# A fused graph kernel: the transposition of the attention weights moves from TensorE to ScalarE copies and a VectorE 32x32 transposition

## The chip, the cores and the metric

The kernel runs on one core of one Trainium2 chip (the core has TensorE, VectorE, ScalarE, GpSimd and the SyncE queue). The metric is the time of one execution on the device in microseconds, as the median of several runs. Lower is better. In the profile PE is TensorE, PEld its weight loads, DVE is VectorE, ACT is ScalarE, POOL is GpSimd and SPq is SyncE's queue of DMAs.

## The reference

The input is x of shape (128, 64, 512), 128 batches of a graph with 64 nodes and 512 features, and an adjacency matrix adj (64, 64). Two layers are computed, each with a residual and a layer norm over the features:

```python
x = layernorm(x + einsum('bnf,nm->bmf', x, adj * adj) + bias)
h = x
z_l, z_g, v = h @ W_lang.T, h @ W_grav.T, h @ W_V.T
A_l = relu(cosine similarity of the rows of z_l), zero on the diagonal
A_g = exp(-|z_g[n] - z_g[m]|^2 / (2 sigma^2)), zero on the diagonal
K   = w * rownorm(A_l * adj) + (1 - w) * rownorm(A_g * adj)
x   = layernorm(x + (K @ v) @ W_O.T)
```

K is a 64x64 matrix for each batch. TensorE multiplies by the transpose of its stationary operand, so K is needed transposed ahead of the product with the values.

## The kernel before, in words

The 128 batches are worked in 16 groups of 8 batches (512 rows, as four pairs of two batches: a tile [128, 4, 512]). Each group goes through: first layer (mix, add_bias, row_stats, norm_rows), the split of its rows into a high and a low half-precision part (h_high, h_low) and their transposition by DMA, the projections z_l and z_g as eight units (project 0 to 7 and diagonal_blocks, results in PSUM banks; each emptied by p_high(j) on ScalarE and p_low(j) on VectorE), the values (values 0 to 3), gram, symmetrise, spread, and then, in the iteration of the next group, the rest: row sums and factors, ks_sb (the mixed K, single precision, 128 partitions x 256 columns), its transposition, and attend, the product with the values. So in the iteration of group g three groups are in work: `before` (g - 1) is finished, g is projected, `nxt` (g + 1) has its first layer done; `split` (g + 2) has its x scaled and split (x_scaled, x_high, x_low), and `third` (g + 3) its squares summed.

Every engine has a hand-written order, in the function `iteration` of its block; engines wait for each other by semaphores that count groups. Group 0 is a first iteration, groups 1 to 12 are a loop of two groups per pass, groups 13, 14 and 15 are written out; groups 14 and 15 have no `split`, group 15 no `nxt`; `back` finishes group 15.

What the text below speaks of:
- ks_sb comes from sum_sides (DVE, L1166), behind row_factors (cfac, L1158) and scale_rows (L1162).
- kernel_t (PE, L656) transposes ks_sb by eight single-precision products with a unit matrix, into PSUM bank ps_v. It lies between project(6) (L534) and diagonal_blocks of side 1 (L546).
- kt_high (ACT, L873) and kt_low (DVE, L1096) split ps_v into the half-precision kt_hi and kt_lo. attend (PE, L686) needs both. TensorE asks for kt_lo (and for y of `nxt`, p_lo of unit 3 and u_lo) in attend_waits, ahead of the last third of the products of diagonal_blocks.
- p_high(j) (L846) and p_low(j) (L1101) empty the bank of unit j. Bank ps_k belongs to unit 4 and then to values(0) (L580), so values(0) waits for p_low(4); gram (L601) waits for p_low(7).
- x_scaled (L830), x_high (L836), h_high (L840) and x_low (POOL, L1486), h_low (POOL, L1491) prepare the later groups.

ScalarE's order between unit 0 and unit 4 is:

```python
p_high(g, 0); p_high(g, 1)
x_scaled(split, 1); p_high(g, 2)
x_scaled(split, 2); p_high(g, 3)
x_high(split, 1)
h_high(nxt, 0); h_high(nxt, 1)
kt_high(before)
x_high(split, 2)
p_high(g, 4)
```

and VectorE's from ks_sb on is: p_low(0), p_low(1), p_low(2), add_bias(nxt, 2) (L1054), p_low(3), add_bias(nxt, 3), row_stats (L1073), kt_low, row_stats, row_moments, p_low(4), residual 0 (L1174), p_low(5) to p_low(7).

Of the kernel before, what the change touches and what calls it, by code (L numbers as in the profile page):

```python
# [29 lines left out]
P = 128  # L30
# [28 lines left out]
def resnorm_graph_kernel(nc, x, adj, bias, w_lang, w_grav, w_v, w_o, gate, log_sigma, out):  # L59
# [20 lines left out]
    with ctx:  # L80
# [6 lines left out]
        def sem(name):  # L87
            return ctx.enter_context(nc.semaphore(name))
# [23 lines left out]
        a_sb = sb("a_sb", [P, ROWS])  # L112
        c_sb = sb("c_sb", [P, ROWS])
        ks_sb = sb("ks_sb", [P, PAIRS * N])
        kt_hi = sb("kt_hi", [P, PAIRS, N], F16)
        kt_lo = sb("kt_lo", [P, PAIRS, N], F16)

# [178 lines left out]
        deg_ready = sem("deg_ready")  # L296
        scaled_ready = sem("scaled_ready")
        ks_ready = sem("ks_ready")
        kt_done = sem("kt_done")
        kthi_ready = sem("kthi_ready")  # L300
        ktlo_ready = sem("ktlo_ready")
# [159 lines left out]
        def _(pe):  # L461
# [33 lines left out]
                    mm = pe.matmul(at[q * N:(q + 1) * N, :], ones16[:, 0:N], xsum[:, :], start=True, stop=True)  # L495
                mm.then_inc(xnorm_done, 1)

            def project(g, j, first, mixed=None, before=None):

                c, s = j % 4, ("lang", "grav")[j // 4]  # L500
                if j == 0:
                    pe.wait_ge(ht_hi_loaded[g.parity], g.half * 64 + 64)
                    pe.wait_ge(ht_lo_loaded[g.parity], g.half * 64 + 64)
                if first:
                    if j in (0, 4):
                        pe.wait_ge(wt_lo, 1 + j // 4)
                    if j < 3:
                        pe.wait_ge(m_copied, j + 1)
                    if j == 4:
                        pe.wait_ge(norm_copied, 2)  # L510
                elif j < 3:
                    pe.wait_ge(ulo_ready, g.prev().count(4, j + 2))
                if j > 4:
                    pe.wait_ge(plo_ready, g.count(8, j - 4))
                passes = [(k, a, b) for k in range(c + 1, DC)
                          for a, b in ((l_hi, ht_hi), (l_hi, ht_lo), (l_lo, ht_hi))]
                for n, (k, a, b) in enumerate(passes):
                    if n == len(passes) - 1 and j == 2:
                        pe.wait_ge(ht_turned, g.count(64, 64))
                        if first:  # L520
                            pe.wait_ge(l_turned[0], 160)
                            pe.wait_ge(m_copied, DC)
                        else:
                            pe.wait_ge(relu_ready, g.prev().count(1, 1))
                            pe.wait_ge(exp_ready, g.prev().count(1, 1))
                        if mixed:
                            mix_waits(mixed, 1)
                    if n == len(passes) - 1 and j == 6:
                        pe.wait_ge(plo_ready, g.count(8, 3))
                        if first:  # L530
                            pe.wait_ge(l_turned[1], 160)
                        if before:
                            pe.wait_ge(ks_ready, before.count(1, 1))
                    pe.matmul(unit_bank[j][:, :], a[s][:, blk(k, c), :], b[g.parity][:, k, :],  # L534
                              start=(n == 0), stop=False, skip_group_check=True)

# [111 lines left out]
                                   skip_group_check=True)  # L648
                mm.then_inc(spread_done, 1)

            def kernel_t(g):

                for p in range(PAIRS):
                    for q in range(2):
                        half = slice(q * N, (q + 1) * N)
                        mm = pe.matmul(ps_v[half, p * N:(p + 1) * N], ks_sb[half, p * N:(p + 1) * N], eye2[half, :],  # L656
                                       start=True, stop=True, skip_group_check=True)
                mm.then_inc(kt_done, 1)
# [42 lines left out]

            def back(g):
                pe.wait_ge(ks_ready, g.count(1, 1))
                kernel_t(g)
                values(g, 3)
                pe.wait_ge(ktlo_ready, g.count(1, 1))
                pe.wait_ge(ulo_ready, g.count(4, 2))
                attend(g, 0, last_ku_bank, on_residual=(0, 1, 2))
                last_residual(g, 2)
                pe.wait_ge(ulo_ready, g.count(4, 4))  # L710
                attend(g, 1, last_ku_bank, on_residual=(0, 1, 2))

            def iteration(g, has_prev, has_next, has_split, has_square):
                first = not has_prev
                before = g.prev() if has_prev else None
                nxt = g.next() if has_next else None
                split = nxt.next() if has_split else None
                third = split.next() if has_square else None
                if has_next:
                    if first:  # L720
                        mix_waits(nxt, 0)
                    mix(nxt, 0)
                project(g, 0, first)
                if first:
                    pe.wait_ge(sq_summed, 2 + DC)
                    pe.wait_ge(norm_copied, 1)
                    pe.matmul(ps_k[:, 2:2 + DC], ones[:, :], ssq[:, 2:2 + DC], start=True, stop=True).then_inc(norm_done, 1)
                project(g, 1, first)
                project(g, 2, first, mixed=nxt)
                diagonal_blocks(g, 0)  # L730
                if first:
                    pe.wait_ge(xsum_ready, 2)
                    pe.wait_ge(xbase_ready, 1)
                    x_norm(split, x_norm_start)
                if has_next:
                    mix(nxt, 1)
                project(g, 4, first)
                project(g, 5, first)
                project(g, 6, first, before=before)
                if has_prev:  # L740
                    kernel_t(before)
                diagonal_blocks(g, 1, before, nxt)
                if has_prev:
                    attend(before, 0, ku_bank)
                    attend(before, 1, ku_bank)
                if has_next:
                    values(g, 0, first)
                    gram(g, first)
                    values(g, 1)
                    values(g, 2)  # L750
                    if has_square:
                        third_norm(g, third, first)
                    values(g, 3, summed=True)
                    symmetrise(g, first)
                    spread(g, split, third)
                else:
                    last_gram(g)
                    values(g, 0)
                    last_residual(g, 0)
                    last_residual(g, 1)  # L760
                    symmetrise_waits(g)
                    symmetrise(g, first)
                    spread(g)
                    values(g, 1)
                    values(g, 2)
# [54 lines left out]
        def _(act):  # L820
# [42 lines left out]
            def exponent(g):  # L863
# [4 lines left out]
                    exp = act.activation(e_sb[:, at], ps_t[:, at], ACT.Exp, scale=cexp[:, 0:1], bias=exp_bias[:, p:p + 1])  # L868
                exp.then_inc(exp_ready, 1)

            def kt_high(g):
                act.wait_ge(kt_done, g.count(1, 1))
                act.activation(kt_hi[:, :, :], ps_v[:, 0:PAIRS * N].rearrange("p (a n) -> p a n", a=PAIRS),  # L873
                               ACT.Copy).then_inc(kthi_ready, 1)

            def last_normalise(g, p):

# [19 lines left out]
                act.activation(m_hi[:, ks, :], m_f32[:, ks, :], ACT.Copy, scale=up[:, 2:3]).then_inc(wt_hi, 1)  # L897

            def back(g):
                kt_high(g)  # L900
                normalise(g.prev(), 3)
                u_high(g, 3)
                for p in range(3):
                    last_normalise(g, p)

            def iteration(g, has_prev, has_next, has_split, has_square):
# [12 lines left out]
                    x_high(split, 0)  # L919
                p_high(g, 0, first)  # L920
                p_high(g, 1, first)
                if has_split and not first:
                    x_scaled(split, 1)
                p_high(g, 2, first)
                if has_split and not first:
                    x_scaled(split, 2)
                p_high(g, 3, first)
                if first:
                    for p in range(PAIRS):
                        x_scaled(split, p)  # L930
# [2 lines left out]
                if has_next:  # L933
                    h_high(nxt, 0)
                    h_high(nxt, 1)
                if has_prev:
                    kt_high(before)
                if has_split and not first:
                    x_high(split, 2)
                p_high(g, 4, first)  # L940
                if has_square and not first:
# [100 lines left out]
        def _(dve):  # L1042
# [48 lines left out]
                dve.tensor_tensor(u_lo[:, p, :], value_bank[p][:, :], u_hi[:, p, :],  # L1091
                                  ALU.subtract).then_inc(ulo_ready, 1)

            def kt_low(g):
                dve.wait_ge(kthi_ready, g.count(1, 1))
                dve.tensor_tensor(kt_lo[:, :, :], ps_v[:, 0:PAIRS * N].rearrange("p (a n) -> p a n", a=PAIRS),  # L1096
                                  kt_hi[:, :, :], ALU.subtract).then_inc(ktlo_ready, 1)

            def p_low(g, j):
                dve.wait_ge(phi_ready, g.count(8, j + 1))  # L1100
# [125 lines left out]
            def back(g):  # L1226
# [7 lines left out]
                sum_sides(g)  # L1234
                u_low(g, 1)
                u_low(g, 2)
                kt_low(g)
                u_low(g, 3)
                def statistics(p):

# [34 lines left out]
            def iteration(g, has_prev, has_next, has_split, has_square):  # L1275
# [34 lines left out]
                p_low(g, 2)  # L1310
                if has_next:
                    add_bias(nxt, 2)
                p_low(g, 3)
                if has_next:
                    add_bias(nxt, 3)
# [317 lines left out]
```

## Time and profile before

| | |
|---|---|
| median of 3 runs | 541.14 us (540.26 to 541.62) |
| the profiled execution | 541.22 us, of which its span is 539.4 us |
| busy in the span: PE, DVE, ACT, POOL | 97%, 78%, 72%, 47% |
| mean granted TensorE clock | 0.997 |
| one group in the middle of the run | 29.90 us |

The span reaches from the first to the last instruction; some 1.8 us of the execution lie around it. A busy share is an average over all stages. A group of rows in the profile gives the line of the kernel, the engine, the operation, output and inputs by name and shape, and how many there are. Matmuls are pipelined: one lasts 0.38 us in the records and the next starts about 0.22 us after it, so that time on TensorE is read from start to start. The same holds in part for ScalarE and VectorE, whose instructions overlap their neighbours by some 0.1 us.

### The profile page before, as it was taken

How to read it: one execution, taken by the hardware profiler on the slowest of the kernel's cores; microseconds unless marked ns; L12 is line 12 of the kernel's file. 1: busy time of each engine (PE TensorE's matmuls, PEld its weight loads, DVE VectorE, ACT ScalarE, POOL GpSimd, SP SyncE). 2: the span in 40 equal slices, each digit the busy share in tenths (PEclk: the TensorE clock that was granted, in tenths of full speed). 3: DMA queues.
4: the chain of work that ended last, by engine and by line, in shares of the span. 5: the costliest groups of instructions: out<-in, count | busy, mean ns of one | idle time of the engine just before them, and what ended most of it. 6: DMA issues, size and time to landing. Idle time of an engine off the chain costs nothing.

```text
span 539.4 us, 17052 instructions
## 1 busy us (share of the span) xinstructions
PE 524.1 (97%) x6577; PEld 300.2 (56%) x6577; DVE 419.5 (78%) x995; ACT 387.2 (72%) x827; POOL 252.4 (47%) x327
## 2 busy tenths in 40 slices
PE   9998899999999999999999999999999999999994
PEld 7643445646465655655564656556564646556551
DVE  1775759798797969697897969696988979696674
ACT  1677836778777888787887878787888876746463
POOL 0443365646365545647363645556463645424011
PEclk9999999999999999999999999999999999999998
DMA  8964574484756658575646657585746563546204
GB/s 215 284 186 111 120 190 96 128 208 104 212 105 196 144 156 194 165 175 140 188 100 209 122 177 163 165 192 161 174 128 188 109 207 56 153 119 168 79 2 156
DMA packets 100734, 82.85 MB, mean 154 GB/s; under 512 B 73952, under 2 KB 78048, under 8 KB 98656
## 3 DMA queue, kind: packets, MB, share of 16 engines
q1 hardware_dynamic: 100704, 82.44, 59.3%
q8 instruction: 20, 0.33, 0.3%
q14 instruction: 10, 0.08, 0.1%
HBM read 21.27 MB, written 16.78 MB: 71 GB/s over the span
## 4 chain that ended last, share of the span: by engine, by line
PE 78%; DVE 5%; ACT 4%; DMA 4%; POOL 3%; SPq 3%; issue 2%; POOLq 0%; DVEq 0%; ACTq 0%
PE proj L580 20%; PE proj L534 14%; PE ps_k L580 7%; PE ps_t L601 7%; PE proj L546 6%; PE ps_k L534 5%; PE front L484 4%; PE ps_t L636 3%; DMA x_in<-in_x 2%; PE ps_k L546 2%; SPq L376 2%; POOL h_lo L1491 2%; PE front L686 2%; PE ps_v L656 2%; PE ps_t L546 1%
## 5 line engine op out<-in xcount | busy, mean ns | idle before, releaser
L1491 POOL TENSOR_TENSOR h_lo<-y,h_hi 128x512 f16<-128x512 f32 x64 | 75.1, 1194 | 45.0 <-ACT h_hi L840 45.0
L1486 POOL TENSOR_TENSOR x_lo<-x_in,x_hi 128x512 f16<-128x512 f32 x60 | 70.7, 1181 | 53.3 <-ACT x_hi L836 53.1
L580 PE MATMUL proj<-m_hi,ht_lo 128*64 128x512 f16 x384 | 73.4, 379 | 1.0 <-DVE t_sb L1116 1.0
L580 PE MATMUL proj<-m_hi,ht_hi 128*64 128x512 f16 x384 | 73.5, 380 | 0.0
L580 PE MATMUL proj<-m_lo,ht_hi 128*64 128x512 f16 x384 | 73.4, 379 | 0.0
L546 PE MATMUL proj<-ht_turn,l_turn 64*64 64x512 f16 x432 | 70.2, 379 | 0.0
L846 ACT ACTIVATE p_hi<-proj 128x512 f16<-128x512 f32 x96 | 51.5, 594 | 17.8 <-PE proj L546 17.8
L1101 DVE TENSOR_TENSOR p_lo<-proj,p_hi 128x512 f16<-128x512 f32 x96 | 60.2, 682 | 1.7 <-ACT p_hi L846 1.7
L851 ACT ACTIVATE uv<-proj 128x512 f16<-128x512 f32 x48 | 28.7, 597 | 40.6 <-PE proj L580 39.1
L1497 POOL TENSOR_TENSOR ve<-mv,eps_ln 128x2 f32<-128x2 f32 x32 | 7.3, 229 | 105.6 <-DVE mv L1080 105.6
L1091 DVE TENSOR_TENSOR uv<-proj,uv 128x512 f16<-128x512 f32 x48 | 33.1, 689 | 24.5 <-ACT uv L851 24.5
L1054 DVE SCALAR_TENSOR_TENSOR y<-front,xinv,bias_b 128x512 f32<-128x512 f32 x60 | 43.3, 743 | 4.7 <-PE front L484 3.4
L840 ACT ACTIVATE h_hi<-y 128x512 f16<-128x512 f32 x64 | 38.4, 632 | 9.3 <-DVE y L1086 9.0
L830 ACT ACTIVATE x_in<-x_in,xscale 128x512 f32<-128x512 f32 x60 | 43.0, 721 | 2.0 <-POOL xscale L1478 2.0
L890 ACT ACTIVATE o<-o,nmr,rstd 128x512 f32<-128x512 f32 x60 | 44.2, 823 | 0.0
L601 PE MATMUL ps_t<-p_hi,ht_hi 128*64 128x128 f16 x512 | 43.8, 219 | 0.2 <-DVE o L1174 0.2
L601 PE MATMUL ps_t<-p_lo,ht_hi 128*64 128x128 f16 x512 | 43.8, 219 | 0.0
L601 PE MATMUL ps_t<-p_hi,ht_lo 128*64 128x128 f16 x512 | 43.8, 219 | 0.0
L885 ACT ACTIVATE o_square<-o,omean 128x512 bf16<-128x512 f32 x60 | 42.5, 715 | 0.4 <-DVE omean L1182 0.4
L1073 DVE BATCH_NORM_STATS2 stats<-y 128x6 f32<-128x512 f32 x64 | 42.0, 680 | 0.0
L825 ACT ACTIVATE x_square<-x_in 128x512 bf16<-128x512 f32 x60 | 37.3, 633 | 6.0 <-issue 3.7
L534 PE MATMUL proj<-ht_hi,l_lang_lo 128*128 128x512 f16 x96 | 36.4, 379 | 2.1 <-issue 2.1
(275 smaller groups left out, 1662.6 us busy)
## 6 DMA issues: line engine op xcount, KB each, us to landing
x_in<-in_x SPq DMA_DIRECT2D x32, 512.0 KB, 7.2
h<-y SPq DMA_DIRECT2D x16, 1024.0 KB, 5.3
out<-o SPq DMA_DIRECT2D x15, 1024.0 KB, 5.2
ht_turn<-ht_hi SPq DMA_DIRECT2D x16, 192.0 KB, 5.0
ht_turn<-ht_lo SPq DMA_DIRECT2D x16, 192.0 KB, 3.4
ht_turn<-ht_hi SPq DMA_DIRECT2D x16, 128.0 KB, 5.1
ht_turn<-ht_lo SPq DMA_DIRECT2D x16, 128.0 KB, 4.2
w_raw_lang<-in_L_gnn_W_lang SPq DMA_DIRECT2D x4, 256.0 KB, 3.4
```

The costliest lines, as they stand in the source:

```text
L534: pe.matmul(unit_bank[j][:, :], a[s][:, blk(k, c), :], b[g.parity][:, k, :], start=(n == 0), stop=False, skip_group_check=True)
L546: return pe.matmul(unit_bank[4 * side + c][cols, :], w, x, start=start, stop=True, skip_group_check=True)
L580: mm = pe.matmul(value_bank[p][q * N:(q + 1) * N, :], a[g.parity][:, k, rows:rows + N], b[:, k, :], start=(n == 0), stop=(n == len(passes) ...
L601: mm = pe.matmul(ps_t[q * N:(q + 1) * N, p * P:(p + 1) * P], t[g.parity][:, c, b * N:(b + 1) * N], a[:, c, b, :, :].rearrange("p s n -> p ...
L830: act.activation(x_in[g.parity][:, p, :], x_in[g.parity][:, p, :], ACT.Copy, scale=xscale[g.parity][:, 0:1]).then_inc(xscaled_ready, 1)
L846: act.activation(p_hi[:, j % 4, :, j // 4, :], by_batch(unit_bank[j]), ACT.Copy).then_inc(phi_ready, 1)
L885: act.activation(o_square[:, p, :], o[:, p, :], ACT.Square, scale=D ** -0.5, bias=omean[:, p:p + 1], accum_out=ovar[:, p:p + 1]).then_inc( ...
L890: act.activation(o[:, p, :], o[:, p, :], ACT.Identity, scale=rstd2[:, p:p + 1], bias=nmr2[:, p:p + 1]).then_inc(out_ready, 1)
L1054: dve.scalar_tensor_tensor(out=y[:, MIXED[p], :], in0=front[p % 2][:, :], scalar=xinv[g.parity][:, 0:1], in1=bias_b[:, :], op0=ALU.mult, o ...
L1101: dve.tensor_tensor(p_lo[:, j % 4, :, j // 4, :], by_batch(unit_bank[j]), p_hi[:, j % 4, :, j // 4, :], ALU.subtract).then_inc(plo_ready, 1)
L1486: pool.tensor_tensor(x_lo[:, p, :], x_in[g.parity][:, p, :], x_hi[:, p, :], ALU.subtract).then_inc(xlo_ready, 1)
L1491: pool.tensor_tensor(h_lo[:, MIXED[n], :], y[:, MIXED[n], :], h_hi[:, MIXED[n], :], ALU.subtract).then_inc(hlo_ready, 1)
```

## The change

In all groups but the last, K is transposed without TensorE. A 64x64 transposition is made of four 32x32 transpositions in place and an exchange of the two off-diagonal blocks. VectorE's transpose turns every 32x32 block where it lies; the exchange of the blocks across partitions is made ahead of it by ScalarE copies. So: kz_copy (ScalarE) copies the whole ks_sb to kz_sb, kz_swap (ScalarE) overwrites the off-diagonal blocks by four copies of 32 partitions x 128 columns, turned_rows (VectorE) transposes kz_sb to kt_sb by blocks, and kt_high and kt_low read kt_sb in place of ps_v. The last group keeps kernel_t, under the name last_kernel_t. TensorE no longer waits for ks_ready in project(6). ScalarE's order is changed around it: x_scaled(1) and x_scaled(2), which stood between the p_high, now stand behind kt_high, kt_high stands ahead of h_high(0) and h_high(1), and kz_copy and kz_swap stand between p_high(1), (2) and (3). On VectorE turned_rows stands between add_bias(2) and p_low(3).

```diff
@@ tensor: project, iteration
-                        if before:
-                            pe.wait_ge(ks_ready, before.count(1, 1))
...
-                project(g, 6, first, before=before)
-                if has_prev:
-                    kernel_t(before)
+                project(g, 6, first)
                 diagonal_blocks(g, 1, before, nxt)
@@ scalar: new functions
+            def kz_copy(g):
+
+                act.wait_ge(ks_ready, g.count(1, 1))
+                act.activation(kz_sb[:, :], ks_sb[:, :], ACT.Copy).then_inc(kz_ready, 1)
+
+            def kz_swap(g):
+
+                act.wait_ge(kz_ready, g.count(5, 1))
+                halves = [tile[:, :].rearrange("p (a c j) -> p c a j", a=PAIRS, c=2) for tile in (kz_sb, ks_sb)]
+                for q in range(2):
+                    for c in range(2):
+                        rows, others = (slice(q * N + i * 32, q * N + i * 32 + 32) for i in (c, 1 - c))
+                        act.activation(halves[0][rows, 1 - c, :, :], halves[1][others, c, :, :], ACT.Copy).then_inc(kz_ready, 1)
+
             def kt_high(g):
-                act.wait_ge(kt_done, g.count(1, 1))
-                act.activation(kt_hi[:, :, :], ps_v[:, 0:PAIRS * N].rearrange("p (a n) -> p a n", a=PAIRS),
-                               ACT.Copy).then_inc(kthi_ready, 1)
+                act.wait_ge(kt_ready, g.count(1, 1))
+                act.activation(kt_hi[:, :, :], by_slot(kt_sb), ACT.Copy).then_inc(kthi_ready, 1)
@@ scalar: iteration
                 p_high(g, 0, first)
                 p_high(g, 1, first)
+                if has_prev:
+                    kz_copy(before)
+                p_high(g, 2, first)
+                if has_prev:
+                    kz_swap(before)
+                p_high(g, 3, first)
+                if has_prev:
+                    kt_high(before)
                 if has_split and not first:
                     x_scaled(split, 1)
-                p_high(g, 2, first)
-                if has_split and not first:
-                    x_scaled(split, 2)
-                p_high(g, 3, first)
...
                     h_high(nxt, 1)
-                if has_prev:
-                    kt_high(before)
                 if has_split and not first:
+                    x_scaled(split, 2)
                     x_high(split, 2)
                 p_high(g, 4, first)
@@ vector
+            def turned_rows(g):
+
+                dve.wait_ge(kz_ready, g.count(5, 5))
+                dve.transpose(out=kt_sb[:, :], in_=kz_sb[:, :]).then_inc(kt_ready, 1)
+
+            def kt_low(g, rows=kt_sb):
                 dve.wait_ge(kthi_ready, g.count(1, 1))
-                dve.tensor_tensor(kt_lo[:, :, :], ps_v[:, 0:PAIRS * N].rearrange("p (a n) -> p a n", a=PAIRS),
-                                  kt_hi[:, :, :], ALU.subtract).then_inc(ktlo_ready, 1)
+                dve.tensor_tensor(kt_lo[:, :, :], by_slot(rows), kt_hi[:, :, :], ALU.subtract).then_inc(ktlo_ready, 1)
...
                 p_low(g, 2)
                 if has_next:
                     add_bias(nxt, 2)
+                if has_prev:
+                    turned_rows(before)
                 p_low(g, 3)
```

## Rows read from the trace of the kernel before

**Rows 1.** One group's stretch: us, busy us (x instructions) by engine, clock, DMA, GB/s

```profile
338.16:368.06 29.90, 29.90 (x405) 17.28 (x402) 25.43 (x59) 23.79 (x51) 15.90 (x21) 1.00 0.64 162
```

**Rows 2.** Timeline of TensorE, group 10: start, us, instruction; around projections 2 and 6

```profile
351.74 0.38 PE L534 MATMUL proj<-ht_hi,l_lang_lo 128*128 128x512 f16 x1
352.05 0.40 PE L546 MATMUL proj<-ht_hi,l_lang_hi 64*64 64x512 f16 x2
...
358.44 0.38 PE L534 MATMUL proj<-ht_hi,l_grav_lo 128*128 128x512 f16 x1
358.75 0.56 PE L656 MATMUL ps_v<-eye,ks_sb 64*64 64x64 f32 x12
359.10 0.40 PE L546 MATMUL proj<-ht_turn,l_turn 64*64 64x512 f16 x1
```

**Rows 3.** Timeline of TensorE, group 10: attend, values(0), gram

```profile
361.07 0.38 PE L686 MATMUL front<-uv,kt_hi 64*64 64x512 f16 x1
...
362.60 0.41 PE L580 MATMUL ps_k<-m_hi,ht_hi 128*64 128x512 f16 x2
...
365.21 0.22 PE L601 MATMUL ps_t<-p_hi,ht_hi 128*64 128x128 f16 x2
```

**Rows 4.** Timeline of ScalarE, group 10, from p_high(1)'s end to p_high(4)

```profile
354.56 0.72 ACT L830 ACTIVATE x_in<-x_in,xscale 128x512 f32<-128x512 f32 x1
...
356.26 0.60 ACT L846 ACTIVATE p_hi<-ps_t 128x512 f16<-128x512 f32 x1
356.73 0.64 ACT L836 ACTIVATE x_hi<-x_in 128x512 f16<-128x512 f32 x1
357.25 1.16 ACT L840 ACTIVATE h_hi<-y 128x512 f16<-128x512 f32 x2
359.48 0.38 ACT L873 ACTIVATE kt_hi<-ps_v 128x256 f16<-128x256 f32 x1 [1.06 <-PE ps_v L656]
359.76 0.62 ACT L836 ACTIVATE x_hi<-x_in 128x512 f16<-128x512 f32 x1
360.78 0.60 ACT L846 ACTIVATE p_hi<-ps_k 128x512 f16<-128x512 f32 x1 [0.40 <-PE proj L546]
```

**Rows 5.** Timeline of VectorE, group 10, from ks_sb to p_low(4)

```profile
355.54 0.43 DVE L1166 TENSOR_TENSOR ks_sb<-c_sb 128x256 f32<-128x256 f32 x1
355.88 1.88 DVE L1101 TENSOR_TENSOR p_lo<-proj,p_hi 128x512 f16<-128x512 f32 x3
...
358.34 0.68 DVE L1101 TENSOR_TENSOR p_lo<-ps_t,p_hi 128x512 f16<-128x512 f32 x1
...
360.19 0.40 DVE L1096 TENSOR_TENSOR kt_lo<-ps_v,kt_hi 128x256 f16<-128x256 f32 x1
360.52 0.68 DVE L1073 BATCH_NORM_STATS2 stats<-y 128x6 f32<-128x512 f32 x1
...
361.46 0.66 DVE L1101 TENSOR_TENSOR p_lo<-ps_k,p_hi 128x512 f16<-128x512 f32 x1
```

**Rows 6.** Timelines of VectorE and TensorE, group 0: p_low(4) and values(0)

```profile
60.03 0.69 DVE L1101 TENSOR_TENSOR p_lo<-ps_k,p_hi 128x512 f16<-128x512 f32 x1
...
60.77 0.41 PE L580 MATMUL ps_k<-m_hi,ht_hi 128*64 128x512 f16 x2 [1.33 <-DVE p_lo L1101]
```

**Rows 7.** VectorE beside GpSimd: timelines; L1158 by ns min/median/max, first and last start

```profile
352.81 1.16 POOL L1486 TENSOR_TENSOR x_lo<-x_in,x_hi 128x512 f16<-128x512 f32 x1 [0.54 <-ACT x_hi L836]
...
352.89 1.09 DVE L1158 TENSOR_TENSOR cfac<-dinv,rk 128x8 f32<-128x8 f32 x1
...
L1158 DVE TENSOR_TENSOR cfac<-dinv,rk x16: 166/788/1094, 84.1 to 523.4; 128x8 f32<-128x8 f32 x16
...
23.60 2.45 POOL L1491 TENSOR_TENSOR h_lo<-y,h_hi 128x512 f16<-128x512 f32 x2
...
23.61 1.43 DVE L1086 TENSOR_SCALAR y<-y,mv,rstd 128x512 f32<-128x512 f32 x1
```

**Rows 8.** The stretch of group 0's wait, columns as in the first group

```profile
58.00:64.00 6.00, 4.67 (x74) 2.56 (x68) 5.34 (x13) 6.00 (x13) 3.13 (x4) 1.00 0.68 141
```

More of the change, by code:

```diff
@@ L114, in resnorm_graph_kernel @@
         ks_sb = sb("ks_sb", [P, PAIRS * N])
+        kz_sb = sb("kz_sb", [P, PAIRS * N])
+        kt_sb = sb("kt_sb", [P, PAIRS * N])
         kt_hi = sb("kt_hi", [P, PAIRS, N], F16)
@@ L298, in resnorm_graph_kernel @@
         ks_ready = sem("ks_ready")
+        kz_ready = sem("kz_ready")
+        kt_ready = sem("kt_ready")
         kt_done = sem("kt_done")
@@ L496, in x_norm_halves, with project @@
                 mm.then_inc(xnorm_done, 1)
-            def project(g, j, first, mixed=None, before=None):
+            def project(g, j, first, mixed=None):
                 c, s = j % 4, ("lang", "grav")[j // 4]
@@ L649, in spread, with last_kernel_t @@
                 mm.then_inc(spread_done, 1)
-            def kernel_t(g):
+            def last_kernel_t(g):
                 for p in range(PAIRS):
@@ L703, in back @@
                 pe.wait_ge(ks_ready, g.count(1, 1))
-                kernel_t(g)
+                last_kernel_t(g)
                 values(g, 3)
@@ L869, in exponent, with last_kt_high @@
                 exp.then_inc(exp_ready, 1)
-            def kt_high(g):
-                act.wait_ge(kt_done, g.count(1, 1))
-                act.activation(kt_hi[:, :, :], ps_v[:, 0:PAIRS * N].rearrange("p (a n) -> p a n", a=PAIRS),
-                               ACT.Copy).then_inc(kthi_ready, 1)
+            def kz_copy(g):
[8 more added lines that the diff above has]
+                        act.activation(halves[0][rows, 1 - c, :, :], halves[1][others, c, :, :], ACT.Copy).then_inc(kz_ready, 1)
+            def kt_high(g):
+                act.wait_ge(kt_ready, g.count(1, 1))
+                act.activation(kt_hi[:, :, :], by_slot(kt_sb), ACT.Copy).then_inc(kthi_ready, 1)
+            def last_kt_high(g):
+                act.wait_ge(kt_done, 1)
+                act.activation(kt_hi[:, :, :], by_slot(ps_v), ACT.Copy).then_inc(kthi_ready, 1)
             def last_normalise(g, p):
@@ L899, in back @@
             def back(g):
-                kt_high(g)
+                last_kt_high(g)
                 normalise(g.prev(), 3)
@@ L1092, in u_low @@
                                   ALU.subtract).then_inc(ulo_ready, 1)
-            def kt_low(g):
+            def turned_rows(g):
+                dve.wait_ge(kz_ready, g.count(5, 5))
+                dve.transpose(out=kt_sb[:, :], in_=kz_sb[:, :]).then_inc(kt_ready, 1)
+            def kt_low(g, rows=kt_sb):
                 dve.wait_ge(kthi_ready, g.count(1, 1))
-                dve.tensor_tensor(kt_lo[:, :, :], ps_v[:, 0:PAIRS * N].rearrange("p (a n) -> p a n", a=PAIRS),
-                                  kt_hi[:, :, :], ALU.subtract).then_inc(ktlo_ready, 1)
+                dve.tensor_tensor(kt_lo[:, :, :], by_slot(rows), kt_hi[:, :, :], ALU.subtract).then_inc(ktlo_ready, 1)
             def p_low(g, j):
@@ L1236, in back @@
                 u_low(g, 2)
-                kt_low(g)
+                kt_low(g, rows=ps_v)
                 u_low(g, 3)
```

## The prediction

> **What bounds the kernel now.** I read the busy shares of the page first, then the windows cut at equal points of successive groups, then the timelines of TensorE, ScalarE and VectorE through one steady group (group 10, 348 to 378 us), then the waits and the queues of GpSimd and SyncE. The windows show what one group costs: 29.90 us, in which TensorE is busy for all 29.90 us at granted clock 1.00, while ScalarE and VectorE are not full [rows 1]. So in a steady group the order of TensorE's work sets the time, and any microsecond taken out of its stream is worth a microsecond, as long as nobody else arrives late. The timelines are then read for how late the others may be.
>
> What the transpose costs TensorE stands in its timeline [rows 2]. The last product of projection 6 starts at 358.44, the eight transposes of kernel_t (sixteen matmul records, single precision) start at 358.75, and the first 64-wide product of the diagonal blocks at 359.10. At projection 2, where no transpose lies between, the same change from whole-array to 64-wide products takes from 351.74 to 352.05, 0.31 us. Without kernel_t the diagonal blocks would therefore start at 358.44 + 0.31 = 358.75, which is 0.35 us sooner.
>
> How much room the others leave is read from the first consumer behind that point: values(0) waits for p_low(4), the subtraction that empties ps_k, and it starts at 362.60 [rows 3]. p_high(4) on ScalarE starts at 360.78 and p_low(4) on VectorE at 361.46 [rows 4, 5], so it is over at 362.12. How far values(0) follows such a subtraction when it does wait is shown in group 0: the subtraction ends at 60.03 + 0.69 = 60.72 and values(0) starts at 60.77, 0.05 us later, after an idle time of 1.33 us that is put down to it [rows 6]. In group 10 it could have started at 362.17. The room is 0.43 us, and the change wants values(0) at 362.25, which leaves 0.08. This is the place to look at.
>
> **The change, part by part.** Taken from TensorE: 0.35 us in each of 15 groups, at most 5.3 us. Taken from ScalarE's and VectorE's reading of ps_v: nothing, they read as many elements from SBUF. The wait for ks_ready leaves TensorE: it cost nothing, since ks_sb is ready at 355.54 + 0.43 = 355.97 [rows 5], 2.5 us before TensorE asks.
>
> Added to ScalarE: a copy of 256 columns and four of 128 columns on 32 partitions. No row shows them. From SBUF a 512-column copy holds the engine for 0.52 us (356.73 to 357.25); from PSUM 512 columns take 0.47 us (356.26 to 356.73) and 256 take 0.28 us (359.48 to 359.76), so 256 columns are worth 0.19 us [rows 4]. That gives 0.33 us for kz_copy and for the new kt_high and 0.23 us for each swap. A swap is bounded below by nothing and above by the 0.61 us of a 512-column scaling (x_scaled lasts 0.73 and overlaps its neighbour by 0.12, as x_high does: 0.64 long, next start after 0.52); I take 0.23, as it is the same operation.
>
> Added to VectorE: one transposition of 256 columns. The nearest rows are kt_lo with 0.40 us and ks_sb with 0.43 us for 256 columns, and 0.68 us for 512, if it needed two passes [rows 5]; below, the 0.17 us that eight columns cost (cfac's shortest, [rows 7]), which no 256 columns can undercut. I take 0.43 until its result is there and 0.33 until the next operation starts (kt_lo holds the engine from 360.19 to 360.52). The Trainium skill, VectorE: DVE Perf Modes, section The three transpose paths, has 311 ns for a 128x128 transposition in bf16; with 128 more columns at one per cycle an estimate from that page is 0.44 us, and the sum below would be 13 x 0.01 = 0.1 us more. No run here shows it yet.
>
> What decides is the new order on ScalarE, which is strict. I walk it on group 10's clock; nothing ahead of 354.56 moves.
>
> - p_high(1) is over and ScalarE free at 354.56 [rows 4]. Its next instruction is kz_copy, which waits for ks_ready: 355.97, start 356.00. Behind it stand p_high(2), the swaps, p_high(3) and everything else. Where the wait was none, 1.44 us go idle; x_scaled(1) and x_scaled(2), which used to fill this time, now stand behind the transposition.
> - kz_copy to 356.33, p_high(2) to 356.80, four swaps to 357.72, p_high(3) to 358.19. p_low(2) wants p_hi at 357.08 and gets it at 356.93: not late.
> - kt_high waits for VectorE's transposition. VectorE's queue is p_low(0), (1), (2) from 355.88 at 0.60 each (three last 1.88, one 0.68), add_bias(2) from 357.68 to 358.34 [rows 5], then the new instruction: swaps are done by then. Its result is there at 358.77, kt_high starts at 358.80. ScalarE idles 0.6 us again.
> - Behind kt_high, ahead of p_high(4), stand x_scaled(1) 0.61, x_high(1) 0.52, h_high(0) and (1) 1.04 (1.16 less an overlap of 0.12), x_scaled(2) 0.61 and x_high(2) 0.52 [rows 4]. With kt_high's 0.33 that is 3.63 us: p_high(4) starts at 362.43 in place of 360.78.
> - It ends 0.60 later, p_low(4) starts at 363.06, ends at 363.75 (0.69, [rows 6]) and values(0) starts at 363.80 in place of 362.60: 1.20 us late, in spite of the 0.35 us that TensorE has gained.
>
> Is anything later still, or made up? VectorE then runs residual(0) and p_low(5) to (7) at the same steps as before, some 1.6 us later, so the last ends at about 366.2; gram could start at 366.3, and values(0) keeps TensorE until 363.80 + 2.61 = 366.41 (gram started at 365.21, 2.61 behind values(0), [rows 3]). So gram is not delayed again, and from there on TensorE's own order rules as before. h_high(0) and (1) come about 3 us later, their GpSimd subtractions and SyncE's four transposing DMAs too; but the second four wait for h_high(2), which is late by some 1.2 us only, as the group is. The next group's VectorE chain up to ks_sb starts from TensorE's mix, so ks_ready keeps its distance, and the delay is paid in each group anew.
>
> kt_low is changed too: it read ps_v, now it has two inputs in SBUF. In the rows cfac, also with two SBUF inputs, took 1.09 us where its shortest is 0.17, and ended at 353.98, as GpSimd's x_lo did (352.81 + 1.16 = 353.97); norm_rows beside two h_lo in a row waited for one of them (1.43 us) and not for both [rows 7]. x_low(1) moves: x_high(1) now ends at 360.38, GpSimd runs to about 361.57, and kt_lo, due at 360.52, would end at 361.85. TensorE asks for it one step of 0.22 us before attend starts at 361.07, that is at 360.85, and reaches values(0) 1.75 us behind that [rows 3], so it would put values(0) at 361.85 + 0.05 + 1.75 = 363.65: hidden under 363.80. The Trainium skill, SBUF — State Buffer, section Who interferes with whom, states that a VectorE instruction with two SBUF inputs contends with a GpSimd instruction that reads SBUF and that the loser waits for the whole instruction; by that rule the trace agrees, and the sum stays.
>
> The sum: 13 groups (1 to 13) have the x_scaled and x_high work between kt_high and p_high(4). 13 x 1.20 = 15.6 us. Groups 14 and 15 lack it (2.26 us), so p_high(4) isn't late and they gain 0.35 each, 0.7 us. The last transpose stays. Net +14.9 us on a profiled run of 541.2 us (span 539.4 and 1.8 around it; the median is 541.1, the same within 0.1): 556.1 us.
>
> **Rivals.**
> - Hidden: all is covered and the change gives its 15 x 0.35 = 5.3 us, 535.9 us. For it: ScalarE has 6.1 us of a group free [rows 1]. Against it: to start values(0) at 362.25, p_high(4) must start by 360.9 and the transposition by 356.8, when VectorE is in p_low(1). It would take a queue that lets p_high(4) pass. 7 in 100; 4 in 100 for a half-hidden delay that about cancels the gain (541).
> - The port decides: p_high(4) is earlier than walked, and kt_lo's wait for x_low(1) sets values(0) at 363.65: 13 x 1.05 - 0.7 = 13.0, 554 us. 12 in 100, with lesser waits down to 548. If GpSimd's next two subtractions (1.16 each) passed first, it would be 13 x 3.37 - 0.7, 584 us; the 1.43 us row speaks against that: 3 in 100.
> - Dear swaps: at 0.61 us each they end at 359.24, and the transposition starts 1.0 us later: 13 x 1.0 more, 569 us. 5 in 100.
> - The clock: TensorE now idles up to 1.6 us a group. If it fell to 1.2 GHz for about as long afterwards, the work of that time would take some 0.8 us more, 13 x 0.8, 566 us. Against it, the stretch of group 0 with that 1.33 us wait kept 1.00 [rows 8]. 3 in 100.
>
> **How the numbers follow.** The walk gets 66 in 100; its own range with the transposition from 0.17 to 0.68 us (0.94 to 1.45 a group) is 553 to 559. From 548 to 565 it takes in the port's case too and leaves out about 2 in 10: hidden and half-hidden, the dear swaps, the clock and the passed port. 0.3% is 1.6 us, about what a measurement of this kernel can tell. Faster 0.07, same 0.04, slower 0.89.
>
> **What would show it.** Right: kernel_t gone in all groups but the last; ScalarE idle before kz_copy (about 1.4) and before kt_high (about 0.6); p_high(4) some 1.6 us later; TensorE waiting for p_lo or kt_lo ahead of attend and values(0); a period of about 31.1 us in groups 2 to 13 and about 29.5 in 14. Wrong: a period under 29.9, p_high(4) idle-waiting for TensorE, or TensorE waiting at another place.

## The result and the profile after

The changed kernel took 563.32 us (median of 4 runs, 560.86 to 564.46) against 541.38 us for the kernel before on the same chip (4 runs): ratio 1.0394, interval 1.036 to 1.0428. The profiled execution took 560.86 us, the fastest of the four, of which 559.0 are its span. It is slower, inside the range, and by more than the 14.9 us of the sum: 19.6 us between the two profiled executions, 21.9 between the medians. In the traces of the versions with turned_rows, its line is L1117, kz_copy L874, kz_swap L883, kt_high L887, kt_low L1121, p_low L1125, values L582, diagonal_blocks L548 (where kz_swap is gone, those behind it carry a number two smaller: L1115 for turned_rows, L1123 for p_low).

One group of after, columns as in [rows 1]:

```profile
354.34:385.83 31.49, 29.72 (x390) 16.03 (x388) 26.66 (x60) 25.59 (x57) 16.04 (x20) 1.00 0.58 154
```

TensorE now idles 1.8 us of 31.49; its clock stays at 1.00 (2.4 GHz) all the same. From the starts of values(0) in successive groups, the trace of after loses against that of before 1.46, 2.30 and 1.27 us in the first three steps (group 0 to 3), 14.36 in the nine steady ones (1.59 to 1.60 each), 1.78 from group 12 to 13, and gains 0.20 and 0.23 in the last two. That is 20.74; group 0 itself began 1.14 us sooner (over all the traces here values(0) of group 0 starts anywhere from 59.4 to 61.8), which leaves the 19.6.

ScalarE in group 10 of after, from p_high(1) on (against [rows 4]; subtract 13.52, by which the last product of projection 6 starts later, 371.96 for 358.44, to come to the clock of the prediction):

```profile
367.10 1.09 ACT L846 ACTIVATE p_hi<-proj 128x512 f16<-128x512 f32 x2 [0.85 <-PE proj L548]
369.51 0.42 ACT L874 ACTIVATE kz_sb<-ks_sb 128x256 f32<-128x256 f32 x1 [1.32 <-DVE ks_sb L1190]
369.84 0.58 ACT L846 ACTIVATE p_hi<-proj 128x512 f16<-128x512 f32 x1
370.44 1.30 ACT L883 ACTIVATE kz_sb<-ks_sb 32x128 f32<-32x128 f32 x4
371.77 0.60 ACT L846 ACTIVATE p_hi<-ps_t 128x512 f16<-128x512 f32 x1
372.39 0.42 ACT L887 ACTIVATE kt_hi<-kt_sb 128x256 f16<-128x256 f32 x1
372.71 0.71 ACT L830 ACTIVATE x_in<-x_in,xscale 128x512 f32<-128x512 f32 x1
373.45 0.63 ACT L836 ACTIVATE x_hi<-x_in 128x512 f16<-128x512 f32 x1
373.99 1.13 ACT L840 ACTIVATE h_hi<-y 128x512 f16<-128x512 f32 x2
375.03 0.71 ACT L830 ACTIVATE x_in<-x_in,xscale 128x512 f32<-128x512 f32 x1
375.76 0.63 ACT L836 ACTIVATE x_hi<-x_in 128x512 f16<-128x512 f32 x1
376.30 0.58 ACT L846 ACTIVATE p_hi<-ps_k 128x512 f16<-128x512 f32 x1
```

Read the starts. ScalarE waits 1.32 us for ks_sb, then never again: every later row begins where the one ahead of it lets it, and p_high(4) comes at 376.30. The four swaps take 1.30 us, 0.307 each and one behind the other. Each x_high that reads what the row just ahead of it wrote (372.71 to 373.45, 375.03 to 375.76) starts 0.74 us after it, not 0.61. Such a pair stood in the trace of before too, as x_scaled(0) and x_high(0) of the same group, 0.76 us from start to start:

```profile
351.34 0.73 ACT L830 ACTIVATE x_in<-x_in,xscale 128x512 f32<-128x512 f32 x1
352.10 0.63 ACT L836 ACTIVATE x_hi<-x_in 128x512 f16<-128x512 f32 x1
```

VectorE and GpSimd in the same group (against [rows 5]):

```profile
371.85 0.43 DVE L1117 STREAM_TRANSPOSE kt_sb<-kz_sb 128x256 f32<-128x256 f32 x1
...
374.27 1.33 DVE L1121 TENSOR_TENSOR kt_lo<-kt_sb,kt_hi 128x256 f16<-128x256 f32 x1
...
376.91 0.69 DVE L1125 TENSOR_TENSOR p_lo<-ps_k,p_hi 128x512 f16<-128x512 f32 x1 [0.37 <-ACT p_hi L846]
...
374.16 1.15 POOL L1512 TENSOR_TENSOR x_lo<-x_in,x_hi 128x512 f16<-128x512 f32 x1 [6.67 <-ACT x_hi L836]
```

and TensorE (against [rows 2, 3]):

```profile
371.96 0.38 PE L536 MATMUL proj<-ht_hi,l_grav_lo 128*128 128x512 f16 x1
372.27 0.40 PE L548 MATMUL ps_k<-ht_hi,l_grav_hi 64*64 64x512 f16 x1
...
375.69 0.37 PE L548 MATMUL proj<-ht_lo,l_grav_hi 64*64 64x512 f16 x1 [1.51 <-issue]
...
377.66 0.41 PE L582 MATMUL ps_k<-m_hi,ht_hi 128*64 128x512 f16 x2 [0.26 <-DVE p_lo L1125]
```

The transposes are gone and the diagonal blocks start 0.31 us behind the last projection product, as foretold. Then TensorE waits twice. First 1.51 us ahead of the last products of the diagonal blocks: the profile calls it issue, but kt_lo ends at 375.60 and the product starts 0.09 behind it. kt_lo lasts 1.33 us beside GpSimd's x_low and 0.42 where it runs alone (below), so 0.91 of the wait is that; the rest is kt_lo's place in VectorE's order, behind row_stats. Then 0.26 us more for p_low(4), which waits for p_high(4) on ScalarE. So ScalarE's order sets the group, and kt_lo, held up beside GpSimd (what the prediction calls the port), lies 0.26 us under it.

### The profile page after: what moved, and what is told of

It is laid out like the page before. It is cut to its first block, busy times and chain, and to the rows that moved or that the text cites. A ratio compares the mean times of both kernels' runs of the same rounds, so it can differ in the third digit from the quotient of the medians.

```text
span 559.0 us, 16659 instructions
## 1 busy us (share of the span) xinstructions
PE 521.4 (93%) x6337; PEld 281.6 (50%) x6337; DVE 438.1 (78%) x1010; ACT 414.2 (74%) x902; POOL 254.1 (45%) x327
## 4 chain that ended last, share of the span: by engine, by line
PE 46%; DVE 17%; ACT 17%; issue 10%; SPq 3%; DMA 3%; POOL 2%; ACTq 1%; DVEq 0%; POOLq 0%
PE proj L582 20%; PE ps_k L582 7%; PE ps_t L603 7%; ACT p_hi L846 4%; ACT x_in L830 3%; DVE stats L1093 3%; ACT h_hi L840 3%; ACT kz_sb L883 3%; PE ps_t L638 3%; DVE y L1106 2%; SPq L380 2%; PE proj L536 2%; DMA h<-y 2%; PE front L488 2%; POOL h_lo L1517 2%
## 5 line engine op out<-in xcount | busy, mean ns | idle before, releaser
L1517 POOL TENSOR_TENSOR h_lo<-y,h_hi 128x512 f16<-128x512 f32 x64 | 77.7, 1233 | 37.9 <-ACT h_hi L840 37.9
L582 PE MATMUL proj<-m_hi,ht_lo 128*64 128x512 f16 x384 | 74.1, 379 | 1.1 <-DVE t_sb L1140 1.1
L582 PE MATMUL proj<-m_hi,ht_hi 128*64 128x512 f16 x384 | 74.2, 379 | 0.0
L582 PE MATMUL proj<-m_lo,ht_hi 128*64 128x512 f16 x384 | 74.1, 379 | 0.0
L548 PE MATMUL proj<-ht_turn,l_turn 64*64 64x512 f16 x432 | 71.8, 384 | 0.0
L1125 DVE TENSOR_TENSOR p_lo<-proj,p_hi 128x512 f16<-128x512 f32 x96 | 60.3, 681 | 1.7 <-ACT p_hi L846 1.7
L836 ACT ACTIVATE x_hi<-x_in 128x512 f16<-128x512 f32 x60 | 37.4, 628 | 1.8
```

The source lines that it names most:

```text
L548: return pe.matmul(unit_bank[4 * side + c][cols, :], w, x, start=start, stop=True, skip_group_check=True)
L582: mm = pe.matmul(value_bank[p][q * N:(q + 1) * N, :], a[g.parity][:, k, rows:rows + N], b[:, k, :], start=(n == 0), stop=(n == len(passes) ...
L1125: dve.tensor_tensor(p_lo[:, j % 4, :, j // 4, :], by_batch(unit_bank[j]), p_hi[:, j % 4, :, j // 4, :], ALU.subtract).then_inc(plo_ready, 1)
L1517: pool.tensor_tensor(h_lo[:, MIXED[n], :], y[:, MIXED[n], :], h_hi[:, MIXED[n], :], ALU.subtract).then_inc(hlo_ready, 1)
```

## The experiments

Two theories stood against each other. The queue theory: p_high(4) is late because x_scaled and x_high wait behind the transposition on ScalarE, with kt_low's port wait next and VectorE's queue behind that. The rivals: the new instructions are dear in themselves, or the port is what counts.

| kernel | median us | ratio to before (interval) | steady group, us |
|---|---|---|---|
| before | 541.4 | | 29.90 |
| after | 563.32 | 1.0394 (1.036 to 1.0428) | 31.49 |
| e1_no_transpose | 538.78 | 0.9951 (0.9932 to 0.997) | 29.63 |
| e2_scaled_early | 548.17 | 1.0127 (1.0108 to 1.0145) | 30.36 |
| e3_kt_low_early | 562.72 | 1.0405 (1.0386 to 1.0425) | 31.49 |
| e4_both | 544.88 | 1.0064 (1.0039 to 1.0088) | 30.09 |
| e5_gap | 559.95 | 1.0353 (1.0333 to 1.0373) | 31.20 |
| e6_no_swap | 562.21 | 1.0393 (1.0366 to 1.0421) | 31.42 |
| e7_order | 535.98 | 0.9918 (0.9892 to 0.9943) | 29.47 |
| e8_xhigh0_early | 544.04 | 1.005 (1.0031 to 1.007) | 30.08 |
| e9_before_order | 540.36 | 0.9977 (0.9963 to 0.9991) | 29.90 |

Each ratio is to the runs of before on its own chip.

**e1_no_transpose**: the kernel before, with kernel_t left out in the iterations of groups 1 to 15, which leaves the last K (kt_high reads what ps_v holds, and waits for ks_sb and for the last product into ps_v in place of kernel_t).

```diff
...
-                if has_prev:
-                    kernel_t(before)
...
```

> The kernel before without kernel_t in all groups but the last: nothing takes its place, kt_high and kt_low read what stands in ps_v, so K is not transposed there and the output is another one. Theory (TensorE's stream sets the time, kernel_t is worth 0.35 us of it in 15 groups): 541.3 - 5.3 = 536 us, period 29.55. Rival (the transposes lie in a gap of the stream, or p_low(4) is the next to be late): 539 to 541 us, period 29.75 to 29.9.

```profile
358.98 0.41 DVE L1098 TENSOR_TENSOR kt_lo<-ps_v,kt_hi 128x256 f16<-128x256 f32 x1
...
359.49 0.37 PE L546 MATMUL proj<-ht_lo,l_grav_hi 64*64 64x512 f16 x1
```

Measured 538.78 us, 0.27 us a steady group and not 0.35. The diagonal blocks do start earlier, but kt_lo is not ready: kt_hi was there at 357.49, but kt_lo runs at 358.98 for 0.41 us in VectorE's old place, and the gated product follows it at 359.49, 0.41 behind the product ahead of it where 0.22 is the step. So with nothing put in its place the removal is worth 0.27 us a steady group while VectorE's order stays. In the last two groups, where kt_lo is not late, it is worth 0.49 (29.38 and 31.08 us against 29.87 and 31.57): from the last product of projection 6 to values(0) TensorE takes 3.67 us in group 14 in place of 4.16. That is more than the 0.35 read ahead of the diagonal blocks.

**e2_scaled_early**: after, with x_scaled(1) and (2) ahead of kz_copy, where ScalarE waits.

```diff
                 p_high(g, 1, first)
+                if has_split and not first:
+                    x_scaled(split, 1)
+                    x_scaled(split, 2)
                 if has_prev:
                     kz_copy(before)
...
-                if has_split and not first:
-                    x_scaled(split, 1)
...
-                    x_scaled(split, 2)
                     x_high(split, 2)
```

> The changed kernel with x_scaled(1) and x_scaled(2) put ahead of kz_copy, into ScalarE's wait for ks_sb. Theory (the work that stands between kt_high and p_high(4) on ScalarE makes p_high(4) late): p_high(4) 1.4 to 1.5 us sooner, then kt_lo's wait for GpSimd holds values(0) at 0.5 us behind the kernel before; period 31.5 to about 30.45, total about 13 us under the changed kernel, 549 us. Rival (the wait for ks_sb and the transposition's place set it, not the work behind): no more than 0.3 us a group, 558 to 563 us.

```profile
359.38 1.33 ACT L830 ACTIVATE x_in<-x_in,xscale 128x512 f32<-128x512 f32 x2
360.83 0.42 ACT L874 ACTIVATE kz_sb<-ks_sb 128x256 f32<-128x256 f32 x1
...
363.70 0.42 ACT L887 ACTIVATE kt_hi<-kt_sb 128x256 f16<-128x256 f32 x1
364.02 0.61 ACT L836 ACTIVATE x_hi<-x_in 128x512 f16<-128x512 f32 x1
...
366.10 0.58 ACT L846 ACTIVATE p_hi<-ps_k 128x512 f16<-128x512 f32 x1
...
365.58 0.58 DVE L1121 TENSOR_TENSOR kt_lo<-kt_sb,kt_hi 128x256 f16<-128x256 f32 x1
...
366.26 0.37 PE L548 MATMUL proj<-ht_lo,l_grav_hi 64*64 64x512 f16 x1 [0.76 <-issue]
```

This is ScalarE in group 10, then kt_low on VectorE and the product behind it on TensorE. From kt_high to p_high(4) there are now 2.40 us in place of 3.91, and each group is 1.13 us shorter. This one move takes back 15 of the 22 us: the place of two instructions, not the cost of the transposition, was most of the loss. What is left waits for kt_low: TensorE idles 0.76 us ahead of the gated product, 0.10 behind kt_lo's end, and no longer waits for p_low(4).

**e3_kt_low_early**: after, with kt_low right behind p_low(3), so that GpSimd's x_low(1) is not yet running. **e4_both**: e2 and e3 together.

```diff
                 p_low(g, 3)
+                if has_prev:
+                    kt_low(before)
...
-                if has_prev:
-                    kt_low(before)
```

> The changed kernel with kt_low right behind p_low(3) on VectorE, ahead of GpSimd's x_low(1). Theory (ScalarE's queue decides, the port's wait lies 0.26 us under it): kt_lo lasts about 0.42 in place of 1.33 us, p_high(4) and values(0) stay, period 31.4 to 31.5, 561 to 563 us. Rival (the port decides): period about 1 us shorter, 549 us.

> Both edits. Theory (two waits, one a little behind the other, and VectorE's queue behind them): values(0) about 0.15 us behind the kernel before, period about 30.1, 543 to 545 us. If ScalarE's queue alone mattered it would be as with the first edit alone, 549; if the port alone, as with the second alone; if the transposition's place alone, 558 to 563.

In e3 kt_lo falls from 1.33 to 0.42 us and the group stays at 31.49: in the steady groups neither the port nor kt_low's place sets anything by itself. In the last two, which have no x_scaled and x_high, it gains 0.49 each against before, as e1 does. In e4 the same move is worth 0.27 us on top of e2, as kt_low was next once ScalarE had been mended: it lasts 0.58 us in e2, so 0.16 of its lateness there is the port and the rest its place in VectorE's order. The Trainium skill, SBUF — State Buffer, section Who interferes with whom, states that a VectorE instruction with two SBUF inputs contends with GpSimd's reads of SBUF; kt_lo's 1.33 us beside x_low and 0.42 alone agree with it. What holds e4 at 30.09 is VectorE, with TensorE waiting 0.31 us for p_low(4) ahead of values(0):

```profile
356.22 1.08 DVE L1182 TENSOR_TENSOR cfac<-dinv,rk 128x8 f32<-128x8 f32 x1
...
358.86 0.43 DVE L1190 TENSOR_TENSOR ks_sb<-c_sb 128x256 f32<-128x256 f32 x1
...
365.18 0.24 DVE L1100 BATCH_NORM_AGGREGATE mv<-stats 128x2 f32<-128x6 f32 x2
365.34 0.66 DVE L1125 TENSOR_TENSOR p_lo<-ps_k,p_hi 128x512 f16<-128x512 f32 x1
```

In its timeline p_low(4) has no wait of its own; it stands in a full queue (p_hi had been there since 365.17, 364.59 + 0.58), and 1.08 us of that queue is cfac, eight columns, held up beside GpSimd's x_low(0) (356.13 to 357.29).

**e5_gap**: after, with the two x_scaled side by side.

```diff
                     x_scaled(split, 1)
+                    x_scaled(split, 2)
...
-                    x_scaled(split, 2)
                     x_high(split, 2)
```

> The changed kernel with one move on ScalarE: behind kt_high stand x_scaled(1), x_scaled(2), then x_high(1), h_high(0), h_high(1), x_high(2), so that no x_high reads what the instruction just ahead of it wrote. Mis-sized terms: in the changed kernel such a pair takes 0.74 us from start to start and not the 0.61 of the sum, so two of them hold p_high(4) back by 0.26 us; it comes 0.26 us sooner, values(0) gains no more than this (the wait for kt_lo lies 0.26 us below), period about 31.25 us, about 560 us. Rival, the pair's order costs nothing: period 31.49, 563 us.

```profile
370.15 0.42 ACT L887 ACTIVATE kt_hi<-kt_sb 128x256 f16<-128x256 f32 x1
370.48 1.32 ACT L830 ACTIVATE x_in<-x_in,xscale 128x512 f32<-128x512 f32 x2
371.70 0.61 ACT L836 ACTIVATE x_hi<-x_in 128x512 f16<-128x512 f32 x1
372.22 1.13 ACT L840 ACTIVATE h_hi<-y 128x512 f16<-128x512 f32 x2
373.26 0.61 ACT L836 ACTIVATE x_hi<-x_in 128x512 f16<-128x512 f32 x1
373.78 0.57 ACT L846 ACTIVATE p_hi<-ps_k 128x512 f16<-128x512 f32 x1
```

From kt_high to p_high(4) it is now 3.63 us, the number of the prediction's sum, with the same instructions that took 3.91. The group is 0.29 us shorter. So this term was mis-sized by the neighbours of the rows that it was read from: there an instruction overlapped the next by 0.12 us, and a pair where the second reads what the first wrote (and waits for its semaphore) does not. The move does one thing more: x_high(1) now comes later, so kt_lo passes ahead of x_low(1) and takes 0.41 us, and the limit 0.26 us below is lifted with it. As e3 lifts that limit alone and gains nothing, the gain is that of ScalarE's pairs.

**e6_no_swap**: after without the four copies of 32 partitions.

> The changed kernel without its four block copies of 32 partitions; the exchange of the off-diagonal blocks is left out of the transposition and the rest kept. Mis-sized terms: p_high(3) would run 1.3 us sooner, but kt_high still waits for VectorE's transposition, which stands behind p_low(0) to (2) and add_bias(2) and starts at most 0.1 us sooner; p_high(4) and values(0) gain 0.1 us or less in a group, 562 to 563 us. Rival, the block copies are what the change costs: over 0.5 us in each of 13 groups, 556 us or less.

```profile
370.88 0.59 ACT L846 ACTIVATE p_hi<-ps_t 128x512 f16<-128x512 f32 x1
372.88 0.42 ACT L885 ACTIVATE kt_hi<-kt_sb 128x256 f16<-128x256 f32 x1 [1.42 <-DVE kt_sb L1115]
...
372.42 0.43 DVE L1115 STREAM_TRANSPOSE kt_sb<-kz_sb 128x256 f32<-128x256 f32 x1
372.78 0.65 DVE L1123 TENSOR_TENSOR p_lo<-ps_t,p_hi 128x512 f16<-128x512 f32 x1
```

Without the swaps ScalarE waits 1.42 us for VectorE's transposition, and the group gains 0.07 us: the swaps stood in a wait. Dear as they are (below), their price is not what the change costs. The transposition lasts 0.43 us and lets the next instruction start after 0.36.

**e7_order**: after, with all its work kept and the orders chosen by what was found: x_scaled(0) to (2) ahead of p_high(0), x_high(0) behind p_high(1), and e3's kt_low.

```diff
                     x_scaled(split, 0)
-                    x_high(split, 0)
+                    x_scaled(split, 1)
+                    x_scaled(split, 2)
                 p_high(g, 0, first)
                 p_high(g, 1, first)
+                if has_split and not first:
+                    x_high(split, 0)
                 if has_prev:
                     kz_copy(before)
...
-                    x_scaled(split, 1)
                     x_high(split, 1)
...
-                    x_scaled(split, 2)
                     x_high(split, 2)
```

> The changed kernel with its work kept and ScalarE's and VectorE's orders changed: x_scaled(0), (1) and (2) ahead of p_high(0), x_high(0) behind p_high(1) and ahead of kz_copy, x_high(1), h_high(0), h_high(1), x_high(2) behind kt_high; on VectorE kt_low right behind p_low(3). Queue theory: GpSimd's x_low(0) no longer stands in the way of cfac (0.9 us of VectorE), ks_sb is ready at 355.05 on group 10's clock of the kernel before, the block copies end at 357.3, p_high(4) starts at about 360.4, nobody is later than TensorE: period 29.55 us, the whole 0.35 us a group gained, about 536 us, faster than the kernel before. Rival, VectorE is full with the added transposition: period over 29.9, 541 us or more.

One group of it (columns as in [rows 1]), cfac over the whole run (ns min/median/max, first and last start), then its end of group 10 on ScalarE, VectorE and TensorE:

```profile
328.71:358.17 29.46, 29.46 (x390) 15.95 (x386) 25.00 (x60) 25.03 (x57) 16.15 (x21) 1.00 0.63 165
...
L1182 DVE TENSOR_TENSOR cfac<-dinv,rk x16: 166/167/169, 83.2 to 516.8; 128x8 f32<-128x8 f32 x16
...
351.14 0.42 ACT L874 ACTIVATE kz_sb<-ks_sb 128x256 f32<-128x256 f32 x1
...
356.41 0.57 ACT L846 ACTIVATE p_hi<-ps_k 128x512 f16<-128x512 f32 x1
...
357.16 0.65 DVE L1125 TENSOR_TENSOR p_lo<-ps_k,p_hi 128x512 f16<-128x512 f32 x1
...
354.81 0.40 PE L548 MATMUL ps_k<-ht_hi,l_grav_hi 64*64 64x512 f16 x1
...
358.17 0.41 PE L582 MATMUL ps_k<-m_hi,ht_hi 128*64 128x512 f16 x2
```

535.98 us, faster than both kernels. TensorE is busy for all of the group again, p_low(4) ends 0.36 us (358.17 less 357.81) ahead of values(0), and cfac takes 0.17 us in every group. The group is 0.43 us shorter than before, more than the 0.35 read ahead of the diagonal blocks: from these to values(0) TensorE takes 3.36 us (354.81 to 358.17) where it took 3.50 with the transposes in front [rows 2, 3]. Both together are the 0.49 of e1's last groups; 0.06 of it is lost again, from values(0) to the end of gram.

**e8_xhigh0_early**: e7, with x_high(0) back behind x_scaled(0), ahead of p_high(0), and x_scaled(2) ahead of kz_copy.

> The reordered version that ran at 536 us with one thing put back: x_high(0) stands right behind x_scaled(0), ahead of p_high(0), as in the kernel before; x_scaled(1) follows it and x_scaled(2) stands ahead of kz_copy. Port theory: x_high(0) releases GpSimd's x_low(0), which again runs beside cfac; cfac ends 0.9 us later, VectorE's queue and with it ks_sb, the transposition and p_low(4) to (7) too, and VectorE is late for TensorE: period 29.9 to 30.1 us, 541 to 543 us. Rival, the place of x_high(0) is indifferent and the gain came from ScalarE's order behind kz_copy alone: period 29.5, 536 us.

```profile
354.04 1.08 DVE L1182 TENSOR_TENSOR cfac<-dinv,rk 128x8 f32<-128x8 f32 x1
...
363.86 0.41 PE L582 MATMUL ps_k<-m_hi,ht_hi 128*64 128x512 f16 x2 [0.32 <-DVE p_lo L1125]
```

cfac is back at 1.08 us (0.77 to 1.09 in the steady groups), TensorE waits 0.32 us for p_low(4), and the group is 30.08: 0.61 us a group hang on when one ScalarE instruction releases GpSimd. The second move is not it: behind x_scaled(2) ScalarE still idles 0.72 us for ks_sb. The time, 544.04, is 1 us above what was expected.

**e9_before_order**: the kernel before with e7's place of x_scaled(0) to (2) and x_high(0).

> Control: the kernel before, transposition on TensorE, with the same new place of x_scaled(0) to (2) and x_high(0) on ScalarE. Queue theory: TensorE sets the period there and has no wait to lose, so 29.90 us a group and 541 us, unchanged. Rival, the order alone is worth something: 539 us or less.

```profile
332.00:361.90 29.90, 29.90 (x404) 17.28 (x402) 24.73 (x61) 23.57 (x52) 16.01 (x21) 1.00 0.64 162
...
L1157 DVE TENSOR_TENSOR cfac<-dinv,rk x16: 166/166/169, 83.5 to 522.5; 128x8 f32<-128x8 f32 x16
```

cfac is short here too, and the group is 29.90 as before: VectorE's gain is idle time while TensorE is full. The 0.2% that is left lies in the start: three waits of TensorE for p_lo, 0.24, 0.19 and 0.18 us, in groups 1 to 3 of before are gone, and the first three steps are 0.42, 0.36 and 0.35 us shorter. So of e7's gain over before, the order alone gives at most 1.1 us; the rest needs the transposes off TensorE.

## Why the prediction was right, and where it was short

- **The direction, the place and the cause were right.** The diagonal blocks follow the projection after 0.31 us, as read, and TensorE lost what it gained behind p_high(4), at the end of ScalarE's new order. e2 shows the cause, by moving only the two x_scaled.
- **1.20 us a group was short**: 1.59 in steady groups. On the prediction's clock p_high(4) started at 362.78 and values(0) at 364.14, against 362.43 and 363.80: 0.34 of the 0.39 missing. Two steps of the walk failed. The larger is the 3.63 us from kt_high to p_high(4), which took 3.91 (x_scaled at 0.61 each in front of its own x_high took 0.74); e5 gives it back. A row with the right neighbours was there to read, 0.76 us in the same group of before (351.34 to 352.10). The smaller is "kt_high starts at 358.80 after 0.6 idle": it started at 358.87 with no idle time, as the swaps took 0.33 each and not 0.23, and p_high(2) and (3) beside them 0.60 and 0.62 and not 0.47. All that filled the foretold idle time and 0.07 more, which e6 gives back. The last 0.05 lies behind values(0): gram starts 2.64 us behind it where it took 2.61 [rows 3], and lasts 0.02 longer; "gram is not delayed again" missed that.
- **The range held by a margin that has no term.** 563.3 us lies above the walk's own 553 to 559, and of the causes that the prediction put above 559 (dear swaps, the clock, the passed port) none set the time. That 565 was wide enough was luck.
- **The gain on TensorE** was put at 0.35 us a group, "at most 5.3 us" in all; it is 0.49 where nothing is late (e1). The walk does not hang on it, as p_high(4) and not TensorE set values(0).
- **The early groups** cost more than steady ones, 2.30 us from group 1 to 2, where TensorE waits 0.81 us for a p_lo at a projection (0.19 in before); the prediction took 13 equal groups. 13 x 1.20 = 15.6 stands against 21.2 measured.
- **Groups 14 and 15** gained 0.20 and 0.23, not 0.35 each: kt_lo still came last, as e3, which has it early, gains 0.49 in each. The prediction had checked values(0)'s room and not that of the gated product.
- **The port** was rightly put under the ScalarE queue: foretold 0.15 below (363.65 against 363.80), measured 0.26 below. The 0.28 us by which it let kt_lo end behind x_low had no row (cfac ended 0.01 behind); that 0.29 was measured is luck. It read cfac's 1.09 us [rows 7] as a sample of the port alone and did not follow it to ks_sb; that cost nothing in before and 0.61 us a group as soon as TensorE had room (e8).
- **The rivals**: hidden is refuted (TensorE waits), dear swaps too (e6), the clock as well (1.00 in the steady group, with 1.8 us idle), and the passed port (kt_lo waited for one subtraction).

## What to carry to other kernels

When work leaves the engine that is full, what it displaces on the receivers' strict orders decides: walk the receiver's queue to the next consumer of the full engine, with each duration read from rows with the same neighbours. Then ask what comes last once that is mended: here kt_low, then VectorE's queue with cfac in it. Work with no waiting consumer (here x_scaled) belongs in the waits ahead of a dependent instruction, not behind it. A stall that costs nothing today (cfac beside GpSimd) is the next bound once the full engine has room, so try the move with the other engines' orders retuned before calling it a loss.

## What the runs showed of the hardware that was not expected

- A ScalarE copy of 32 partitions x 128 columns in single precision took 0.307 us with 0.33 from start to start, and the instruction ahead of it lost its overlap too (p_high(2) 0.60 to the next start with a swap behind it, 0.48 in e6). The Trainium skill, ScalarE: Activation LUTs, section What ACT_TABLE_LOAD costs, gives 186 ns + 0.833 ns a column for an activation with immediate scale and bias, an estimate of 293 ns here, close to the 307; it also has neighbours overlap by about 93 ns, which these four did not. Whether it is their 32 partitions, or their four pieces of 32 columns, that stops it was not tried.
- On ScalarE x_high started 0.74 us behind the x_scaled whose output it reads, where the two stood next to each other; with another instruction next, x_scaled's step was 0.61.
- VectorE's transposition of 128 x 256 in single precision took 0.43 us, as a subtraction of that size did (kt_lo, 0.42).
